# The row of softmax maxima: transposed on TensorE and copied by ScalarE instead of moved by a DMA

### What does this kernel compute?

```python
qg4 = q.reshape(B, KV, G, S, D)
scores = jnp.einsum('bkgsd,bktd->bkgst', qg4, k) / jnp.sqrt(jnp.asarray(D, q.dtype))
attn = jax.nn.softmax(scores, axis=-1)
out = jnp.einsum('bkgst,bktd->bkgsd', attn, v)
out = out.reshape(B, H, S, D).transpose(0, 2, 1, 3).reshape(B, S, H * D)
out = out * jax.nn.silu(gate)
return out @ Wo
```

### Which lines change?

`nmax` becomes plain float32. The DMA is gone. In the turn after a head's scores, TensorE transposes its four columns of maxima (128 x 1 each) into partition 0 of bank 7, and ScalarE copies the 512 values to row 96 of `qT`. Tiles of queries are now 128 consecutive ones. The bank is shared with the output projection and the turning of the result by further waits.

```diff
--- before.py
+++ after.py
@@ -216,7 +216,7 @@
         qT = sb("a_qT", [P, H, S], F32R)
         kT = [sb(f"a_kT{p}", [P, KV, S], F32R) for p in range(2)]
         v = sb("a_v", [P, KV, TT, D])
-        nmax = sb("a_nmax", [P, H, TT], F32R)
+        nmax = sb("a_nmax", [P, H, TT])
         probs = sb("a_probs", [P, KV, G, TT, S])
         gate = [sb(f"a_gate{p}", [P, KV, S]) for p in range(2)]
         tanh = sb("a_tanh", [P, S])
@@ -242,7 +242,8 @@
         dup_ready = signal("dup_ready", 2)
         s_done = signal("s_done", 2 * H)
         max_ready = signal("max_ready", 2 * H)
-        mrow_in = signal("mrow_in", H, unit=16)
+        mrow_done = signal("mrow_done", H)
+        mrow_ready = signal("mrow_ready", H)
         st_done = signal("st_done", H * TT)
         exp_ready = signal("exp_ready", H * TT)
         pv_done = signal("pv_done", KV * TT)
@@ -298,22 +299,9 @@
             sp.dma_start(rope[:], io["rope"].rearrange("(t p) a r -> p t a r", p=P)).then_inc(consts_in, 16)
             sp.dma_start(wo[:], io["wo"].rearrange("(g p) c -> p g c", p=P)).then_inc(consts_in, 16)
             sp.dma_start(xtok[:], io["x"].rearrange("b (t p) c -> p (b t) c", p=P)).then_inc(xtok_in, 16)
-            def max_rows(n):
-
-                for h in range(H):
-                    sp.wait_ge(mrow_in.sem, mrow_in.at(n, h))
-                    sp.sem_inc(passed, 1)
-                    sp.wait_ge(st_done.sem, st_done.past(n, (h + 1) * TT))
-                    sp.sem_inc(passed, 1)
-                    sp.wait_ge(max_ready.sem, max_ready.at(n, 2 * h + 2))
-                    sp.dma_start(qT[SPLIT:SPLIT + 1, h, :].bitcast(F32).rearrange("o (p t) -> o p t", t=TT),
-                                 nmax[:, h:h + 1, :].bitcast(F32)).then_inc(mrow_in.sem, 16)
-
             with sp.Fori(0, B - 1) as m:
                 sp.wait_ge(head_done.sem, head_done.at(m, 1))
                 sp.dma_start(xstage[:], x_dram[m + 1]).then_inc(x_loaded.sem, 16)
-                max_rows(m)
-            max_rows(B - 1)
 
         CONSTS = 7 * 16
         SETS = 4
@@ -408,15 +396,28 @@
                 if h >= 6 and half == 0:
                     pe.wait_ge(head_read.sem, head_read.at(n, PIECE["turn", h] + 1))
                 for t in range(2):
-                    queries = qT[0:SPLIT, h, :].rearrange("d (p t) -> d t p", t=TT)[:, 2 * half + t]
-                    last = pe.matmul(ps[:, S_BANK + t, :], queries, kT[p][0:SPLIT, h // G, :],
+                    q = (2 * half + t) * P
+                    last = pe.matmul(ps[:, S_BANK + t, :], qT[0:SPLIT, h, q:q + P], kT[p][0:SPLIT, h // G, :],
                                      start=True, stop=True)
                 last.then_inc(s_done.sem, 1)
 
+            def max_row(n, h):
+
+                pe.wait_ge(max_ready.sem, max_ready.at(n, 2 * h + 2))
+
+                pe.wait_ge(mrow_ready.sem, mrow_ready.at(n, h))
+                if h == 5:
+                    pe.wait_ge(norm_link.sem, norm_link.past(n, 1))
+                if h == 7:
+                    pe.wait_ge(xs_ready.sem, xs_ready.past(n, 2))
+                for t in range(TT):
+                    last = pe.transpose(ps[0:1, TAIL_BANK, t * P:(t + 1) * P], nmax[:, h, t:t + 1], ident[:])
+                last.then_inc(mrow_done.sem, 1)
+
             def scores_t(n, p, h, tiles):
 
                 if tiles[0] == 0:
-                    pe.wait_ge(mrow_in.sem, mrow_in.at(n, h + 1))
+                    pe.wait_ge(mrow_ready.sem, mrow_ready.at(n, h + 1))
                 for t in tiles:
                     i = h * TT + t
                     pe.wait_ge(exp_ready.sem, exp_ready.at(n, i - NST + 1))
@@ -439,15 +440,19 @@
 
             def out_project(n):
                 pe.wait_ge(og_ready.sem, og_ready.at(n, KV))
-                pe.wait_ge(xs_ready.sem, xs_ready.past(n, 2))
+                pe.wait_ge(mrow_ready.sem, mrow_ready.at(n + 1, 5) if n_has_next(n) else mrow_ready.at(n, H))
                 for t in range(TT):
                     for g in range(KV):
                         last = pe.matmul(ps[:, TAIL_BANK, t * C:(t + 1) * C], og[:, g, t * P:(t + 1) * P], wo[:, g, :],
                                          start=(g == 0), stop=(g == KV - 1))
                 last.then_inc(wo_done.sem, 1)
 
+            def n_has_next(n):
+                return not (isinstance(n, int) and n == B - 1)
+
             def turn_result(n):
                 pe.wait_ge(norm_link.sem, norm_link.at(n, norm_link.per - 1))
+                pe.wait_ge(mrow_ready.sem, mrow_ready.at(n + 1, 7) if n_has_next(n) else mrow_ready.at(n, H))
                 for t in range(TT):
                     last = pe.transpose(ps[:, TAIL_BANK, t * P:(t + 1) * P], y[:, t, :], ident[:])
                 last.then_inc(xn_turned.sem, 1)
@@ -462,6 +467,8 @@
 
                     if cur:
                         scores(n, p, j, 0)
+                    if has_before:
+                        max_row(bn, bh)
                     slot(0)
                     if j in WEIGHTED:
                         back, g, tiles = WEIGHTED[j]
@@ -532,6 +539,9 @@
                         if x := slot_piece(n, p, j, i, cur, nxt):
                             read_piece(*x)
 
+                    if has_before:
+                        act.wait_ge(mrow_done.sem, mrow_done.at(bn, bh + 1))
+                        act.copy(qT[SPLIT:SPLIT + 1, bh, :], ps[0:1, TAIL_BANK, :]).then_inc(mrow_ready.sem, 1)
                     slot(0)
                     if has_before:
                         exponentials(bn, bh, [0, 1])
@@ -567,7 +577,7 @@
             def maxima(n, h, half):
                 dve.wait_ge(s_done.sem, s_done.at(n, 2 * h + half + 1))
                 if half == 0:
-                    dve.wait_ge(mrow_in.sem, mrow_in.past(n, h + 1))
+                    dve.wait_ge(mrow_done.sem, mrow_done.past(n, h + 1))
                 dve.tensor_reduce(nmax[:, h, 2 * half:2 * half + 2], ps[:, S_BANK:S_BANK + 2, :], AX_X,
                                   ALU.max, negate=True).then_inc(max_ready.sem, 1)
```

### What does the profiler show before the change?

The page is one execution under the profiler, slowest core; times in us unless marked ns, Lnnn a source line. Parts: engine busy times, 40 slices in busy tenths (PEclk is TensorE's granted clock), DMA queues, the critical chain, the costliest instruction groups (busy, mean ns, idle before and its releaser), DMA issues.

```text
span 1237.9 us, 28033 instructions
## 1 busy us (share of the span) xinstructions
PE 1072.8 (87%) x8896; PEld 654.8 (53%) x8896; DVE 916.6 (74%) x1528; ACT 786.6 (64%) x2012; POOL 588.9 (48%) x525
## 2 busy tenths in 40 slices
PE   4898999999899862799999997997799999997996
PEld 3545454554545430466666666543466666666542
DVE  1557667676776652799999997565799999996685
ACT  3555554555555320699999998322799999997344
POOL 2000001010000004999999996212899999995132
PEclk8899998999999885999999999999899999999998
DMA  3000000000000002011111111101111111111001
GB/s 103 1 10 2 10 10 0 9 0 9 1 8 1 1 1 87 19 36 36 25 34 34 25 34 26 37 1 27 26 28 35 34 25 34 34 25 27 1 24 46
DMA packets 34416, 28.60 MB, mean 23 GB/s; under 512 B 13450, under 2 KB 24500, under 8 KB 34356
## 3 DMA queue, kind: packets, MB, share of 16 engines
q1 hardware_dynamic: 34356, 27.84, 9.3%
HBM read 8.82 MB, written 2.10 MB: 9 GB/s over the span
## 4 chain that ended last, share of the span: by engine, by line
PE 26%; issue 15%; DVE 10%; POOL 8%; ACT 1%; POOLq 1%; DMA 1%; DVEq 1%; SPq 0%; ACTq 0%
PE ps_b L996 5%; PE ps_b L1144 5%; PE ps_b L1153 3%; DVE b_ss L1335 3%; PE ps_b L1066 3%; POOL b_qk L924 3%; PE ps_b L1050 3%; PE ps_b L1091 3%; POOL b_rn L905 2%; DVE b_rc L1328 2%; PE ps_b L1028 2%; POOL b_rn L900 2%; DVE b_rs L1330 2%; PE ps_b L1040 1%; DVE xs L1419 1%
## 5 line engine op out<-in xcount | busy, mean ns | idle before, releaser
L1241 ACT ACTIVATE b_probs<-ps_b,b_bias,b_rn 128x128 f32<-128x128 f32 x512 | 226.6, 463 | 17.9 <-DVE b_bias L1349 17.9
L571 DVE TENSOR_REDUCE a_nmax<-ps_a 128x2 fp32r<-128x1024 f32 x128 | 156.1, 1220 | 106.0 <-PE ps_a L412 102.9
L524 ACT ACTIVATE a_probs<-ps_a 128x512 f32<-128x512 f32 x256 | 139.4, 599 | 128.9 <-PE ps_a L423 128.6
L905 POOL TENSOR_TENSOR b_rn<-b_rn,b_mhalf 128x16 f32<-128x16 f32 x64 | 187.2, 2925 | 0.7 <-POOL b_rn L900 0.7
L341 POOL TENSOR_TENSOR a_og<-a_outs,a_rden 128x512 f32<-128x512 f32 x16 | 20.4, 1277 | 333.0 <-DVE a_rden L618 333.0
L996 PE MATMUL ps_b<-b_wqkv,b_hT 128*128 128x512 f32 x256 | 128.3, 625 | 24.7 <-POOL b_hT L893 17.0
L1361 DVE TENSOR_TENSOR b_probs<-b_probs,b_rden 128x512 f32<-128x512 f32 x128 | 147.5, 1192 | 2.2
L412 PE MATMUL ps_a<-a_kT,a_qT 96*128 96x512 f32 x256 | 103.2, 486 | 17.6 <-DVE a_nmax L571 15.6
L423 PE MATMUL ps_a<-a_qT,a_kT 97*128 97x512 f32 x256 | 108.0, 493 | 10.3 <-DMA a_qT<-a_nmax 9.8
L911 POOL TENSOR_TENSOR b_qk<-b_rc,b_rs 128x512 f32<-128x512 f32 x64 | 81.3, 1270 | 65.9 <-DVE b_rs L1330 65.9
L917 POOL TENSOR_TENSOR b_qk<-b_rc,b_rs 128x512 f32<-128x512 f32 x64 | 107.5, 1680 | 0.0
(11 more groups left out here) (126 smaller groups left out, 2324.6 us busy)
## 6 DMA issues: line engine op xcount, KB each, us to landing
b_vmix<-b_v SPq DMA_DIRECT2D x128, 128.0 KB, 2.3
a_xstage<-in_x SPq DMA_DIRECT2D x8, 256.0 KB, 2.9
out_x<-xtok SPq DMA_DIRECT2D x8, 256.0 KB, 2.3
b_wqkv<-in_wqkv SPq DMA_DIRECT2D x2, 768.0 KB, 5.1
a_qT<-a_nmax SPq DMA_DIRECT2D x64, 2.0 KB, 1.9
c_w<-in_w SPq DMA_DIRECT2D x2, 341.0 KB
b_xpos<-in_xpos SPq DMA_DIRECT2D x1, 512.0 KB, 4.1
b_wo<-in_lwo SPq DMA_DIRECT2D x2, 256.0 KB, 5.3
```

What stands on the lines that cost most here:

```text
L524: act.activation(probs[:, h // G, h % G, t, :], ps[:, ST_BANK + i % NST, :], ACT.Exp, scale=SM_SCALE).then_inc(exp_ready.sem, 1)
L571: dve.tensor_reduce(nmax[:, h, 2 * half:2 * half + 2], ps[:, S_BANK:S_BANK + 2, :], AX_X, ALU.max, negate=True).then_inc(max_ready.sem, 1)
L905: pool.tensor_tensor(rn[:, t, :], rn[:, t, :], mhalf[:], ALU.pow).then_inc(rn_link.sem, 1)
L1241: act.activation(probs[:, t % 2, e, :], ps[:, S_BANK + r, a * P:(a + 1) * P], ACT.Exp, scale=rn[:, t, h:h + 1], bias=bias[:, t % 2, e:e + ...
```

### How fast was the old version?

| | before |
|---|---|
| time, median of 3 runs | 1241.4 us (1240.41 to 1248.01) |
| the profiled execution: time, span | 1240.41 us, 1237.9 us |
| TensorE matmuls busy | 1072.8 us (87%) |
| VectorE busy | 916.6 us (74%) |
| ScalarE busy | 786.6 us (64%) |
| GpSimd busy | 588.9 us (48%) |
| mean granted TensorE clock | 0.957 |

### What did the forecast say?

The prediction took TensorE to bound the attention stage, busy 51.87 of 56 us. Its terms, 29 - 19 - 10 + 8 = +8 us, gave 1249 us, 8 in 10 between 1226 and 1272 us.

### What happened to the run time?

Run time went up by 1.3%.

| | before | changed |
|---|---|---|
| time, median | 1242.09 us (1240.41 to 1248.01, 4 runs) | 1258.05 us (1254.88 to 1260.5, 4 runs) |
| ratio to the kernel before | | 1.0127, 95% interval 1.0102 to 1.0151 |
| the profiled execution: span | 1237.9 us | 1257.0 us |
| the last weighted matmuls of the attention batches start at | 451.23 us | 469.24 us |
| mean granted TensorE clock | 0.957 | 0.960 |

The kernel is slower by 16 us in the medians and by 19.1 us in the two profiled spans. 18.0 us of the 19.1 are there when the attention batches end (451.23 against 469.24 us); the stages behind them add the other 1.1 us. So the loss lies almost wholly in the batches.

A forecast was written before the change was run, and what follows sets the result against it.

The forecast's parts named there:

- first step: Attention stage: TensorE sets the pace, busy 51.87 of 56 us, so time put on or taken off it counts, plus new waits.
- the two savings: Attention stage, time taken off: 19 us for the contiguous queries' weight loads and about 10 us for the row's DMA wait.
- Four transposes per head, 29 us more: TensorE in the attention stage: 256 added 128-column transposes, four per head at 0.45 us, 64 x 0.45 = 29 us more.
- Contiguous queries, 19 us less: Score matmuls: weight load falls from 315 towards 199 ns, 0.15 us off each of 128 pairs, 19 us less.
- the opposite case: Score matmuls: full 0.12 us off all 256 loads, 30 us less, pays for the transposes; 1230 us; over 1% faster 0.27.
- The wait for the row's DMA goes, 10 us less: Attention stage: the 9.8 us wait for the DMA of the row of maxima disappears, taken as 10 us less.
- New waits, 8 us: Attention batches: waits for ScalarE's row copy and, in turns 0 and 6, the shared bank; 1 us per batch, 8 in all.

### Why was the prediction wrong?

The forecast was 1249 us, 8 us slower; measured were 1258 us, 16 us slower, ratio 1.0127. The direction was right, and the single durations it used were close. What failed is its first step, that TensorE sets the pace all through the attention stage, so that every microsecond put on or taken off TensorE counts: the two savings and the transposes were put on the path at their face value. The distance of only 8 us is partly luck, as the transposes were taken 14 us too high and the two savings together 27 us too high.

In what follows a batch is one of the eight sequences, worked in eight turns, one per head; an undisturbed batch is one in which TensorE's granted clock did not drop. Its length is taken from the starts of VectorE's maxima, 16 per batch.

**Main cause.** The slowdown has two parts. The new row of maxima shares an accumulation bank with the previous batch's result, so at the start of a batch (turn 0) TensorE waits until ScalarE has copied that result out (1.18 us idle), and in turn 6 until VectorE has added its residual (0.52 us idle); with the transposes only moved behind other matmuls in these two turns the kernel came down from a ratio of 1.0127 (1.0107 when measured again) to 1.0040. The other part is the transposes' own TensorE time: with one instead of four the ratio was 1.0075, and with both edits it was 1.0012, level with the kernel before. An undisturbed batch took 52.0 us before and 54.8 us changed: 1.26 us for the bank, and 1.4 us for three transposes, thus an estimated 1.9 us for four (1.4 x 4/3); less 0.3 us for the faster weight load that makes the 2.8 us found. One more copy of about 0.4 us per head on ScalarE changed nothing (ratio 1.0126), so it is not the load of the row's copy there.

**"Four transposes per head, 29 us more."** The duration was right (0.43 to 0.53 us for four, 0.45 assumed). But in turns 1 and 4 VectorE sets the pace and in turns 2 and 6 nearly so, and there they cost little or nothing: with three of the four left out the first interval of turn 1 and the two of turn 4 stayed at 6.18 and 6.25 us, to 0.01, while in turns 0, 3 and 7 one interval each became 0.33 us shorter. On the path they are about 15 us (8 x 1.9, the same estimate).

**"Contiguous queries, 19 us less."** The load did fall from 315 to 196 ns. A pair of score matmuls (queries times keys) became shorter where it followed a wait (0.70 to 0.57 us); right behind the product with the keys on the partitions it held TensorE 0.46 to 0.48 us, in two turns 0.61 to 0.62, in both kernels: the load hidden. And of what the other pairs gained, at least half was taken up again in the next interval. With the strided queries put back alone a batch took 0.3 us more: worth 2 us, not 19. This was the largest error, and the opposite case, that the loads would pay for the transposes, falls with it. The Trainium skill, "SBUF — State Buffer", section "Door 1: The DMA port swizzle", says that SBUF has 16-byte lines and that "each access that crosses to a new line pays a penalty"; by that, every fourth 4-byte query is a new line each time. The trace agrees: 315 ns at that stride, 196 ns contiguous.

**"The wait for the row's DMA goes, 10 us less."** Of the 9.8 us, 6.4 came back as a wait for ScalarE's copy of the row at the same place, and the rest was worth nothing. In turn 4 TensorE waited 1.08 us for the DMA before and 0.74 us for the copy after, but there VectorE is behind with its reciprocals: the two intervals of that turn are 6.25 us before and 6.26 after. A wait on TensorE is worth something only where the wait after it does not take the time up again.

**"New waits, 8 us."** The step named the right turns, 0 and 6, and the slack in turn 4, and its size was near: 1.26 us per undisturbed batch, 10 us for eight and about 8 us with the first two batches, which have no such wait. For the single batch the estimate of 1 us was a little low; it left out what stands ahead of the last reader: ScalarE's two copies come behind two exponentials of 1.08 us together.

**What it left out** is the clock. Over the six middle batches before, drops to the 1.2 GHz level in turn 5 cost 3.9 us, in the changed kernel 1.2 us. In the kernel with one transpose per head it was 7.9 us. These are single executions, but the mean granted clock says the same over many: 0.944 to 0.958 in the kernel before, 0.958 to 0.967 changed, 0.952 to 0.955 with one transpose. Why one batch has the drop and the next does not, with the same intervals up to then, stays open.

The sum by the runs is 15 for the transposes, 10 for the bank, 2 less for the loads and nothing for the DMA, 23 us; less some 3 us for the clock and about 2 us for the first two batches, which lost 2.2 and 1.4 us instead of 2.8 each, that is 18 us, against 16 (medians) to 19 (profiled spans) measured.

### What carries over to other kernels?

Before a saved or added duration is put on the path, see for each stage which engine sets its pace: the starts of one instruction that recurs through the loop, compared turn by turn, show where the same microsecond counts and where it is slack. And when new work borrows a buffer, the price is the wait for the last reader of the old content, which includes everything that stands ahead of that reader in its engine's program; placed a few instructions later, the work may miss that wait: here this saved 1.1 us in turn 0 of a batch, and cost 0.2 us where there was no wait to miss.

### What did the runs show of the hardware that was not expected?

A weight load of a single column took 85 ns on average against 193 to 196 ns for 128 columns: four transposes of 128 x 1 held TensorE 0.43 to 0.53 us, about as long as four of 128 x 96 (0.36 to 0.53 us in the kernel before).

Taking work off TensorE lowered its clock here: with one transpose per head instead of four the mean granted clock was 0.952 to 0.955 in ten executions, against 0.958 to 0.967 in nineteen of the changed kernel. In the profiled ones it fell to 0.50 behind turn 4 in four of six batches, against two of six; but with one more ScalarE copy per head, and the same TensorE program as the changed kernel, it fell in none of the six, so single executions vary too.

The number of partitions hardly mattered for ScalarE's copies: one partition of 512 elements took 573 ns, 64 partitions 574 to 582 ns.
